# One y tile computed before output tile 1, and two x pieces split around the last c tile, in a batched attention kernel

## The edit

On TensorE the first y tile of the second half is computed in iteration 3, between the transposes and av tile 1; the other three stay ahead of iteration 4. The bank order follows. On VectorE, in iteration 3, the row scales and the low part of that y tile come ahead of the residual of av tile 1. At the end of every batch but the last, ScalarE copies x piece 0 before the high part of c tile 7 and piece 1 behind it; VectorE splits piece 0 right behind the last c sum, ahead of the row scales, and piece 1 ahead of the low part of c tile 7, instead of both behind it.

```diff
     for it in range(NT):
-        if it % (NT // 2) == 0:
-            order += [("y", it // (NT // 2), e) for e in range(KD)]
+        if it == 0:
+            order += [("y", 0, e) for e in range(KD)]
+        if it == NT // 2:
+            order += [("y", 1, e) for e in range(1, KD)]
         if it + LEAD < NT:
             order.append(("v", it + LEAD))
+        if it == NT // 2 - 1:
+            order.append(("y", 1, 0))
         if it >= 2:
             order.append(("av", it - 2))
...
# TensorE
-            def y_half(b, h, last):
+            def y_tiles(b, h, tiles, last):
...
-                for e in range(KD):
+                for e in tiles:
...
                 for it in range(NT):
-                    if it % (NT // 2) == 0:
-                        y_half(b, it // (NT // 2), last)
+                    if it == 0:
+                        y_tiles(b, 0, range(KD), last)
+                    if it == NT // 2:
+                        y_tiles(b, 1, range(1, KD), last)
                     if it + LEAD < NT:
                         v_tile(b, it + LEAD, ("v", it + LEAD), b, last)
                     scores(b, it, last)
                     if it >= 1:
                         transposes(b, it - 1)
+                    if it == NT // 2 - 1:
+                        y_tiles(b, 1, range(1), last)
                     if it >= 2:
                         values(b, it - 2, last)
...
# ScalarE
-                c_high(b, NT - 1)
                 if last:
+                    c_high(b, NT - 1)
                     probs_hi(b, NT - 1)
...
                 else:
-                    for c in range(2):
-                        split_x(b + 1, c)
+                    split_x(b + 1, 0)
+                    c_high(b, NT - 1)
+                    split_x(b + 1, 1)
                     probs_hi(b, NT - 1)
...
# VectorE
                         probs_low(b, it - 1)
+                        row_scales(b, it - 1)
+                        y_low(b, 1, 0, last)
                         residual(b, it - 2, last)
-                        y_low(b, 1, 0, last)
-                        row_scales(b, it - 1)
                         c_low(b, it - 1)
...
                     c_add(b, it)
+                if not last:
+                    split_x(b + 1, 0)
                 row_scales(b, NT - 1)
                 shift_of(b, NT - 3)
...
                 else:
+                    split_x(b + 1, 1)
                     c_low(b, NT - 1)
-                    for c in range(2):
-                        split_x(b + 1, c)
                     rest(b, NT - 1)
```

## The program it belongs to

```python
q, k, v = jnp.split(x @ W_qkv + b_qkv, 3, axis=-1)
scores = jnp.where(mask, jnp.einsum('bid,bjd->bij', q, k) / np.sqrt(d), -jnp.inf)
A = jax.nn.softmax(scores, axis=-1)
C = w0 * v_prev + w1 * v + w2 * v_next          # rows i-1, i, i+1 of v
out = jnp.einsum('bij,bjc->bic', A, C)
out = out - diagA[:, :, None] * (w2 * v_next)
x = _layernorm(x + out)
x = _layernorm(x + ffn(x))                      # 512 -> 2048 -> 512, gelu, ternary weights
```

## The kernel as it stood

| what | value |
| --- | --- |
| median of three runs | 1810.22 us (1808.99 to 1812.15) |
| the profiled execution's own time | 1809.55 us |
| its span | 1807.8 us |
| PE busy | 1751.7 us (97%) |
| DVE busy | 1163.4 us (64%) |
| ACT busy | 475.6 us (26%) |
| POOL busy | 567.3 us (31%) |
| mean granted TensorE clock | 0.99 of full speed |
| one batch, from the restart of PE at one batch boundary to the next (327.75 to 429.15 in the chain of waits) | 101.4 us |

### Its profile

The page is one execution under the profiler, slowest core; times in us unless marked ns, Lnnn a source line. Parts: engine busy times, 40 slices in busy tenths (PEclk is TensorE's granted clock), DMA queues, the critical chain, the costliest instruction groups (busy, mean ns, idle before and its releaser), DMA issues.

```text
span 1807.8 us, 23522 instructions
## 1 busy us (share of the span) xinstructions
PE 1751.7 (97%) x8018; PEld 1454.3 (80%) x8018; DVE 1163.4 (64%) x2188; ACT 475.6 (26%) x791; POOL 567.3 (31%) x583
## 2 busy tenths in 40 slices
PE   9999999999999999798899999999999999999998
PEld 6888888887888888686688888888888888888886
DVE  3786867686776868477885556555565556556554
ACT  2232413232232413344122222222222212222221
POOL 2546455364546455253201201112021211112020
PEclk9999999999999999898899999999999999999999
DMA  6224151423224141347412331133212331133201
GB/s 224 88 82 145 58 162 64 151 68 122 82 80 141 58 162 64 128 157 270 139 18 80 93 93 31 62 93 93 70 38 78 93 93 33 61 91 93 70 1 47
DMA packets 209774, 170.70 MB, mean 94 GB/s; under 512 B 138576, under 2 KB 140880, under 8 KB 209232
## 3 DMA queue, kind: packets, MB, share of 16 engines
q1 hardware_dynamic: 209744, 170.33, 31.7%
HBM read 87.44 MB, written 33.55 MB: 67 GB/s over the span
## 4 chain that ended last, share of the span: by engine, by line
PE 82%; DVE 10%; issue 4%; DMA 2%; ACT 1%; SPq 0%; DVEq 0%; POOL 0%; POOLq 0%
PE psum L463 30%; PE psum L1051 25%; PE psum L1037 25%; DVE c_sum L794 1%; DVE rows L815 1%; DVE bn L819 1%; PE psum L499 1%; PE psum L573 1%; DMA x_scratch<-rows 1%; DVE rows L807 1%; DVE v L757 1%; DVE c_lo L799 1%; DVE diag_junk L763 1%; DVE neg_max L787 1%; DVE xT_lo L740 0%
## 5 line engine op out<-in xcount | busy, mean ns | idle before, releaser
L1051 PE MATMUL psum<-w2t,hid_hi 128*128 128x512 f32 x1024 | 400.1, 391 | 8.1 <-DVE hid_lo L1147 8.1
L1037 PE MATMUL psum<-x1T_hi,weights 128*128 128x512 f32 x1024 | 399.7, 390 | 0.9 <-issue 0.9
L1051 PE MATMUL psum<-w2t,hid_lo 128*128 128x512 f32 x1024 | 399.8, 390 | 0.0
L1037 PE MATMUL psum<-x1T_lo,weights 128*128 128x512 f32 x1024 | 399.5, 390 | 0.0
L1086 ACT ACTIVATE hid<-psum,b_col 128x512 f32<-128x512 f32 x256 | 176.6, 690 | 735.8 <-PE psum L1037 717.5
L1145 DVE CAST hid_hi<-hid 128x512 fp32r<-128x512 f32 x256 | 124.3, 485 | 347.4 <-ACT hid L1086 345.6
L1051 PEld LDWEIGHTS psum<-w2t,hid_hi 128*128 128x128 f32 x1024 | 192.9, 188 | 49.6 <-issue 9.6
L1037 PEld LDWEIGHTS psum<-x1T_hi,weights 128*128 128x128 f32 x1024 | 193.2, 189 | 41.7 <-issue 1.3
L1037 PEld LDWEIGHTS psum<-x1T_lo,weights 128*128 128x128 f32 x1024 | 193.0, 188 | 40.2
L1051 PEld LDWEIGHTS psum<-w2t,hid_lo 128*128 128x128 f32 x1024 | 192.9, 188 | 39.9
L1147 DVE TENSOR_TENSOR hid_lo<-hid,hid_hi 128x512 fp32r<-128x512 f32 x256 | 203.8, 796 | 8.8
(11 more groups left out here) (89 smaller groups left out, 2632.8 us busy)
## 6 DMA issues: line engine op xcount, KB each, us to landing
rows<-x_in SPq DMA_DIRECT2D x64, 256.0 KB, 2.9
x_scratch<-rows SPq DMA_DIRECT2D x64, 256.0 KB, 2.1
stage<-x_scratch SPq DMA_DIRECT2D x16, 1024.0 KB, 5.7
x_rows<-x_scratch SPq DMA_DIRECT2D x15, 1024.0 KB, 6.8
x1T_raw<-x_blocks SPq DMA_DIRECT2D x240, 64.0 KB, 2.3
out<-stage SPq DMA_DIRECT2D x15, 1024.0 KB, 8.7
v_prev<-v SPq DMA_DIRECT2D x64, 224.0 KB, 2.6
v_next<-v SPq DMA_DIRECT2D x64, 224.0 KB, 2.5
```

The lines of the kernel that those rows point to most:

```text
L1037: mm = pe.matmul(main_ps[f % 2], w1t[:, d, f * P:(f + 1) * P], part[:, u, d, :], start=(d == 0 and part is x1T_hi), stop=(d == KD - 1 and ...
L1051: mm = pe.matmul(out_ps[t], part[:, f % 4, t * P:(t + 1) * P], w2t[:, f, :], start=(f == 0 and part is hid_hi), stop=(f == KF - 1 and part ...
```

## Measured

The kernel needs nearly the same time, 0.49% more.

| what | before | after |
| --- | --- | --- |
| median of 12 runs | 1809.95 us (1806.71 to 1812.92) | 1818.48 us (1814.44 to 1822.49) |
| ratio to before, 95% interval | | 1.0049 (1.0039 to 1.0058) |
| the profiled execution: its span | 1807.8 us | 1816.9 us |
| PE busy | 1751.7 us | 1755.9 us |
| DVE busy | 1163.4 us | 1155.1 us |

The account below looks back on a forecast made before the run. The prediction took TensorE to bound the attention stages, so only its idle time counts. It summed 1810.2 + 3.6 + 1 + 7 = 1821.8 us and said 1821 us, as some may be absorbed, range 1812 to 1826 us.

Parts of the forecast that it names:

- The middle wait moves instead of going: Middle: y tile fills the 1.40 us, second y tile waits for its bank; loses 0.45 us per batch, 3.6 in eight.
- VectorE idles at the boundary, and everything behind is later: Batch boundary: VectorE idles 1.3 us instead of 0.3, the v take comes about 1.0 us later; seven boundaries cost 7 us.
- About 1 us more in the last batch: Middle of the last batch: a weight sum behind the exp lengthens the wait for the bank, about 1 us more.
- The other side, 1798 us: Rival: bank free in time, VectorE catches up; 1.1 us per batch, 0.5 per boundary saved, 1798 us; chance of faster 0.10.

## Afterwards

### Why the prediction was right in direction, and which terms were mis-sized

The main cause of the 8.5 us is the order of work on ScalarE and VectorE, whose queues are in order, at two places. In the middle of a batch TensorE's work was moved early, but the copy that frees its bank stayed behind an exp, so the wait came back a few products later and a little longer (1.45 us for 1.40). At the boundary a split whose input wasn't there yet was put ahead of ready work on VectorE, which idled 1.23 us instead of 0.26 and so was late for the take that TensorE waits for. Both parts of the change cost time: a batch takes 101.40 us before, 101.67 with the y tile moved alone, 102.14 with the x pieces moved alone and 102.52 with both (means of five batches). The largest part is the boundary's: 0.78 us of the 1.12.

- **The middle wait moves instead of going.** The forecast was that the y tile fills the 1.40 us and that TensorE then waits for the bank of this same tile, whose copy stands behind the exp. This was right: the wait is 1.45 us and ends with the copy's low part. Moving only this copy ahead of the exp, with VectorE's low part and one weight sum following it, made the kernel 1800.84 us instead of the 1813.90 us of the y tile moved alone. The exp ended when forecast; the size was off, 0.27 instead of 0.45 us per batch. From the start of the copy to the restart of TensorE it took 1.52 us (375.96 to 377.48), where the forecast had 1.65: the two copies took 1.43 us, as forecast, but it added about 0.2 us for rounding and the restart, where the rows leave 0.09. And the second y tile had started at 372.80 before, not at 372.7. Against this the forecast left out 0.1 us: the first step of TensorE behind a wait takes 0.34 us instead of 0.23, and this now comes behind the second y tile's start.
- **VectorE idles at the boundary, and everything behind is later.** The forecast was that the split of the first x piece, moved ahead of ready work, leaves VectorE idle and delays all behind it. It idles 1.23 us where it idled 0.26, as forecast (1.3 and 0.3), and the third v tile starts 0.78 us later, not 1.0; about 0.1 us of the difference is a second gap that VectorE had before and has no longer. With the row scales put back ahead of the first piece the loss per batch fell from 0.78 to 0.38 us, and VectorE's idle time from 1.23 to 0.75 us. The Trainium skill, PSUM — Partial Sum Buffer, section Engine vs sequencer instructions, says that the queues of ScalarE and VectorE are strictly first in, first out; by that rule ready work that stands behind can't fill this gap, and the trace agrees: the exp that the row scales need had ended 5 us before VectorE stood idle for 1.23 us.
- **About 1 us more in the last batch.** The forecast was that a weight sum between the exp and the copy lengthens the middle wait there. This was right in cause and size: the wait is 2.58 us in the last batch and 1.45 in the others, 1.1 us more. It reached the end of the attention: the exps of tiles 0 to 3 of that batch start 7.2 us later than before, and those of tiles 4 to 7 start 8.5 us later.
- **The sum.** 3.6 + 1 + 7 = 11.6 us were added up and 11 us forecast; 8.5 us were measured. The rows give 8 x 0.27 = 2.2 us where 3.6 were forecast, 1.1 for 1, and 7 x 0.78 = 5.5 for 7 (5.2 by the mean of the x pieces moved alone): 8.5 to 8.8 us. So the middle and the boundary were mis-sized, the middle by 1.4 us and the boundary by 1.5 to 1.8.
- **The other side, 1798 us.** It needed the bank to come free in time. It doesn't with the copy behind the exp; where the copy was moved ahead of it, 1800.84 us were measured, with the boundary left as it was.

What stays open: the median of the y tile moved alone is 4.4 us above before (2.9 to 6.5 by the interval), and the rows give 3.3 us. The two parts alone give medians 4.4 and 5.5 us above before, 9.9 in sum, where both together gave 8.5; the intervals leave room for this. In the profiled executions the first batch differs from kernel to kernel by up to 3.5 us beyond the effect of the change, so a part of such a remainder can lie there, but this wasn't isolated. At the boundary, no run tells what the c copy between the pieces costs by itself.

### What to carry to other kernels

When a product is moved ahead to fill a wait, move in the same step the copy that frees its buffer, and find the next product that needs this buffer: here six products lay between, about 1.4 us, and the copy came behind an exp. When a consumer's work is moved ahead on an in-order engine, look at whether its input is there by then; if it isn't, the ready work that no longer stands ahead of it leaves a gap, here 1.23 us instead of 0.26, and what follows is later by about the difference. A wait that vanishes from the list proves nothing; compare the length of one whole loop iteration, which showed a difference of 0.27 us here, where single runs of one kernel lay 4 to 8 us apart.

### What the runs showed of the hardware

The same sum of 128x512 f32 on VectorE took 1.77 us in the middle (371.94) and 0.68 us at the boundary (423.89):

```profile
371.94 1.77 DVE L804 TENSOR_TENSOR c_sum<-c_sum,v_prev 128x512 f32<-128x512 f32 x1
```

Around the first, GpSimd was at its own four operations on v tiles, 1.3 to 1.7 us each; at the second it had none of them. Before the change the same sum, 1.77 us long at 367.44, stands right ahead of the take of v tile 6 (369.13) that ended the wait of 1.40 us. So the 1.1 us that it took longer than at the boundary can be a large part of that wait, which is argued from the rows and not shown by a run. The Trainium skill, SBUF — State Buffer, section Who interferes with whom, says that such a VectorE operation with both inputs in SBUF contends with GpSimd's reads; the two durations agree, though no run here took GpSimd's work away.

The mean granted clock of TensorE in the first 60 us differed between executions: 1.00 in the profiled one before, 0.97 after and 0.94 with the x pieces moved alone. The restart that ends the first batch was at 124.97, 127.23 and 129.21 us. Taking off what the changes cost per batch (1.12 and 0.78 us), 1.1 and 3.5 us are left there, so spans of single executions can't show effects of this size.

The same happened in the last batch, where TensorE waits 8.04 us (before) and 7.49 us (after) for sums of weights that a DMA brings. The 48 products behind this wait took 11.22 us at a mean granted clock of 0.75 before, and 9.98 us at 0.85 after; in the other four executions they took 10.85 to 11.46 us. With the 0.5 us less of waiting this brought the delay of the profiled kernel after from 8.97 us, at the start of that batch, to 7.20 us at its first exp.
